# Two adaLN blocks with a selective scan and a mixture of experts: taps broadcast by TensorE, step weights as an outer product, gate rows later, and a new written-out order

## The chip, the cores and the metric

The kernel runs on the 8 cores of one Trainium2 chip, one sequence of the batch per core, with no exchange between the cores. The time is that of the slowest core for one launch, in device microseconds. Before the change it is 319.03 us, the median of 3 runs (317.61 to 320.46). Five engines work side by side, each through its own queue in order, and wait for each other only by semaphores: PE (TensorE, matmuls), ACT (ScalarE, functions by table), DVE (VectorE), POOL (GpSimd), and SP, which only issues DMAs.

## The reference

For each of 8 sequences x of 1024 tokens by 128 channels:

```python
mod = (silu(c) @ wmod).reshape(8, 6, 1, 128)      # sa, ca, ga, sb, cb, gb, gates kept at least 0.25 from 0
# block 0
h = layernorm(x) * (1 + ca) + sa
xc, z = split(h @ W_in)                            # 256 channels each
xc = silu(conv4(xc) + conv_b)                      # causal, per channel, 4 taps
dt_raw, B, C = split(xc @ W_x)                     # 1, 16, 16 columns
dt = softplus(dt_raw @ W_dt + b_dt)                # W_dt is 1 x 256
s[t] = exp(dt * A) * s[t-1] + dt * B * xc          # 256 channels x 16 states
y = (sum over states of s * C + D * xc) * silu(z)
x = x + ga * (y @ W_out)
h = layernorm(x) * (1 + cb) + sb
x = x + gb * (top-2 mixture of 8 experts (128 wide, silu) + gated shared expert)(h)
# block 1: the same frame; a 3-tap conv, 128 channels, 16 states, dt of rank 64,
# the states summed without C (C multiplies the sum), and 8 linear experts with top 2
```

All of it is in fp32.

## The kernel before

**Tiling.** Channels lie on the 128 partitions. The time of block 0 is cut in four chunks of 256 tokens (`E0`), that of block 1 in five (128, 256, 256, 256, 128: `E1`). A state scan needs a pair (channel, state) on each partition: a *pair of scans* p of block 0 covers 32 channels by 4 states on the partitions and 2 more state indices i along the free axis. So a chunk has 16 pairs p (`PC0`), block 0 has 64; block 1 has 8 a chunk and 40 in all (q).

**One pair of block 0.** SP spreads `dt` and `dtx` (dt times x) to four partitions each (`dt_rep0`, `dtx_rep0`, line 659, 8 spreads of each per chunk). ACT makes `da` = exp(A dt), twice 256 columns (`exp0`, L998). DVE makes `u` = dtx times B (`product`, L1198), where `b_rep` holds B, written by PE (`spread_b`, L1513), and runs two scans (`scan0`, L1213). POOL multiplies the states with C (`hc`, L855, into the ring `sums0`), and PE sums over the states for four pairs at once (`sums0`, L1533). C comes over DRAM (`rows0`, `c0`). Rings decouple these: `da0` holds DP0 pairs, `h` holds HP, `sums0` SP0, and `u` 2.

**Ahead of the scans of a chunk.** Statistics and norm (`stats`, `aggr`, `var_eps`, `rstd`, `shift`, `norm`), a transpose (`xnT`, L1453), modulation (`hT`, L945), then the in-projection with the convolution folded in: for each tap a weight matrix `w_conv0` = W_in times the tap, made by POOL (L770) from taps that one DMA broadcasts to all partitions. `xs0` (L1466, L1468) is 8 matmuls of 256 columns and two one-row bias matmuls, then silu on ACT. `xdbl0` (L1489) gives dt_raw, B and C; ACT copies them out; `dtpre0` (L1498, L1500) multiplies dt_raw, one row, with W_dt and adds the bias, four one-row matmuls. Softplus is abs, exp and ln on ACT (L975, L980, L985) and `dt0` on DVE (L1180). POOL makes `dtx` (L839).

**After the scans of a chunk.** `ygate0`, `out0`, `residual0`, the second norm, routing (`route`, 12 small DVE operations), then ten expert halves by pairs (`h1`, `silu_h`, `cb`, `hw0`, `second0`) and `residual_moe0`. Block 1 has `u1` on POOL, `exp1` on ACT (`da1` lies in the PSUM memory of `b_rep` and `u`), `scan1` on DVE (ring `sums1` of SP1 pairs), `sums1` on PE, and at the end `mix1`: 64 DVE operations of 128 columns, one per expert and tile.

**The order** is written out: `PLANNED` gives for each engine the place of every step, and each engine runs its list from the top. A step that waits holds all behind it. `BANKS` gives each use of the four PSUM banks `mm`; `KEEP_WARM` says how many filler matmuls (L1388) go ahead of each such use, 153 in all. At the start PE also runs `WARM` = 12 and `WARM_MORE` = 14 fillers. The weights that only the set-up uses (`first`, `mods`, the tap broadcast, low-rank factors, `gate_sign`) share the memory of `sums0`, so the first `hc` waits for all set-up. Gates: PE makes `gate_rows`, DVE four operations (`gates`, lines 1137 to 1144), POOL folds them into three weight packs (`fold_out0`, `fold_moe0`, `fold_blk1`).

ACT's functions lie in two tables: silu in one, exp and ln in the other. In the order of before there are 46 table loads.

## Time and profile before

| | |
|---|---|
| median of 3 runs | 319.03 us (317.61 to 320.46) |
| the profiled execution | 319.48 us, span 317.8 us (core 7, the slowest of 309.5 to 317.8) |
| PE busy | 260.5 us, 82% (with fillers) |
| DVE busy | 250.4 us, 79% |
| ACT busy | 212.7 us, 67% |
| POOL busy | 171.8 us, 54% |
| DMA queue q1 | 22.07 MB, 27.9% of 16 engines' span |

A group of rows in the profile names line, engine, operation and tiles. Idle time is put down to what ended it (`<-`). A single fp32 matmul shows as two entries ("x8" is four matmuls). The clock column is the granted clock of TensorE as a share of 2.4 GHz; it has two levels, 1.00 and 0.50. A busy PE is a modelled one. "SPq" is SP issuing DMAs.

### The profile page before, as it was taken

Reading aid. Unit: us, or ns where it says so; the run is one execution under the profiler, and the core shown is the slowest. Engines: PE = TensorE matmul, PEld = TensorE weight load, DVE = VectorE, ACT = ScalarE, POOL = GpSimd, SP = SyncE. Lnnn points to the kernel's source line nnn. Section 1 sums busy time; section 2 is a strip of 40 time slices with the busy share of each in tenths; the row PEclk is TensorE's granted clock in tenths of the full one; section 3 lists DMA queues with packets and bytes.
Section 4 is the critical chain, followed back from the end, with each engine's and each line's share of the span. In section 5 each row is a group of like instructions: output and inputs, shape, how many; then the busy total and the mean of one; then the engine's idle time right before and its main releaser. Section 6 shows DMA issues by size and latency. Waiting matters only on the chain.

```text
span 317.8 us, 5234 instructions; the slowest of 8 cores (309.5 to 317.8 us)
## 1 busy us (share of the span) xinstructions
PE 260.5 (82%) x1548; PEld 184.1 (58%) x1548; DVE 250.4 (79%) x581; ACT 212.7 (67%) x466; POOL 171.8 (54%) x230
## 2 busy tenths in 40 slices
PE   7899899996984897898679987769788954888982
PEld 7766776553762575766656776447565633557530
DVE  1120599829499999989999999988789899995486
ACT  3444689439379699799978987498977977505100
POOL 7533199149374654667666556698426779613000
PEclk9995589567599589999999999969799969597597
DMA  5595832370382038012000700010041172000000
GB/s 101 125 253 151 206 78 73 70 194 4 85 193 56 4 87 224 24 52 49 2 1 5 198 3 0 1 37 32 1 110 34 69 181 54 1 2 17 0 18 25
DMA packets 20094, 22.39 MB, mean 70 GB/s; under 512 B 2361, under 2 KB 18145, under 8 KB 19938
## 3 DMA queue, kind: packets, MB, share of 16 engines
q1 hardware_dynamic: 20066, 22.07, 27.9%
q8 instruction: 12, 0.20, 0.3%
q14 instruction: 16, 0.13, 0.1%
HBM read 8.75 MB, written 0.72 MB: 30 GB/s over the span
## 4 chain that ended last, share of the span: by engine, by line
PE 38%; DVE 24%; ACT 14%; issue 9%; DMA 6%; POOL 4%; SPq 3%; DVEq 1%; ACTq 0%; POOLq 0%
DVE h L1213 7%; DVE sums L1229 5%; PE mm L1466 4%; DVE x L1314 4%; PE mm L1533 4%; ACT da L998 4%; ACT L908 3%; PE mm L1614 3%; DMA sums<-in_spread 2%; PE mm L1590 2%; PE b_rep L1513 2%; DVE u L1198 2%; SPq L659 2%; PE mm L1388 2%; PE mm L1498 2%
## 5 line engine op out<-in xcount | busy, mean ns | idle before, releaser
L855 POOL TENSOR_TENSOR sums<-h,c_rep 128x512 f32<-128x512 f32 x64 | 80.8, 1271 | 47.5 <-DVE h L1213 36.8
L1213 DVE TENSOR_TENSOR_SCAN h<-da,carry,u 128x256 f32<-128x256 f32 x96 | 66.8, 733 | 0.5
L998 ACT ACTIVATE da<-dt_rep,pack_mix 128x256 f32<-128x256 f32 x128 | 56.4, 498 | 11.7 <-DVE h L1213 8.6
L1388 PE MATMUL mm<-ident 128*128 128x128 f32 x306 | 43.9, 294 | 2.2 <-ACT h_act L1047 1.1
L1198 DVE TENSOR_TENSOR u<-dtx_rep,b_rep 128x512 f32<-128x512 f32 x64 | 43.6, 687 | 2.1
L1388 PEld LDWEIGHTS mm<-ident 128*128 128x128 f32 x306 | 40.1, 207 | 7.0 <-issue 3.5
L908 ACT ACT_TABLE_LOAD x23 | 29.5, 1283 | 0.4
L890 POOL TENSOR_TENSOR u<-rep 128x256 f32<-128x256 f32 (+1 forms) x24 | 21.8, 931 | 13.2 <-DMA rep<-ddx 6.9
L930 ACT ACTIVATE xn<-x,shift,rstd 128x128 f32<-128x128 f32 x32 | 14.1, 483 | 21.9 <-POOL shift L830 21.8
L1533 PE MATMUL mm<-sums,state_sum 128*32 128x256 f32 x256 | 20.8, 456 | 8.6 <-POOL sums L855 8.6
L1614 PE MATMUL mm<-pack_moe,hw 128*128 128x128 f32 x144 | 21.9, 298 | 5.7 <-DVE hw L1258 4.3
L1614 PEld LDWEIGHTS mm<-pack_moe,hw 128*128 128x128 f32 x144 | 19.4, 206 | 10.4 <-DVE hw L1258 7.4
L1213 DVE TENSOR_TENSOR_SCAN h<-da,u 128x256 f32<-128x256 f32 x32 | 20.1, 671 | 6.6 <-POOL sums L855 6.0
L1590 PE MATMUL mm<-hB,pack_moe 128*128 128x256 f32 x80 | 22.6, 413 | 1.1 <-ACT xs L956 0.6
L890 POOL TENSOR_TENSOR u<-dtx_rep,dt_rep 128x512 f32<-128x512 f32 x16 | 20.2, 1307 | 6.0 <-DVE sums L1229 6.0
L1314 DVE SCALAR_TENSOR_TENSOR x<-mm,comb,x 128x128 f32<-128x128 f32 x64 | 20.0, 346 | 1.9 <-PE mm L1686 0.7
L1229 DVE TENSOR_TENSOR_SCAN sums<-b_rep,carry,u 128x256 f32<-128x256 f32 (+1 forms) x32 | 19.6, 662 | 0.1
L1229 DVE TENSOR_TENSOR_SCAN sums<-u,carry 128x256 f32<-128x256 f32 (+1 forms) x32 | 19.6, 660 | 0.0
L1686 PE MATMUL mm<-pack_blk,hB 128*128 128x512 f32 x32 | 17.6, 667 | 2.2 <-DVE x L1314 1.4
L1546 PE MATMUL mm<-sums,state_sum 128*32 128x256 f32 (+1 forms) x160 | 12.0, 435 | 9.1 <-DVE sums L1229 9.1
L1466 PE MATMUL mm<-hA,w_conv 128*128 128x256 f32 x64 | 18.6, 441 | 0.0
L1533 PEld LDWEIGHTS mm<-sums,state_sum 128*32 128x32 f32 x256 | 7.7, 125 | 18.0 <-POOL sums L855 10.9
(179 smaller groups left out, 505.0 us busy)
## 6 DMA issues: line engine op xcount, KB each, us to landing
dt_rep<-dt SPq DMA_DIRECT2D x32, 128.0 KB, 2.7
dtx_rep<-dtx SPq DMA_DIRECT2D x32, 128.0 KB, 2.7
c_rep<-rows SPq DMA_DIRECT2D x4, 512.0 KB, 3.8
dt_rep<-ddx SPq DMA_DIRECT2D x16, 128.0 KB, 2.8
pack_moe<-in_moe SPq DMA_DIRECT2D x1, 1216.0 KB, 12.1
rep<-ddx SPq DMA_DIRECT2D x16, 64.0 KB, 2.1
dtx_rep<-rows SPq DMA_DIRECT2D x2, 512.0 KB, 3.9
rep<-ddx SPq DMA_DIRECT2D x8, 128.0 KB, 2.7
```

Source lines behind the costliest of these rows:

```text
L855: pool.tensor_tensor(sums0[:, p % SP0, :, 0:n], h[:, p % HP, :, 0:n], v, ALU.mult).then_inc(s_hc, 1)
L890: pool.tensor_tensor(u1[:, q % UP, :, 0:n], b_rows, dtx_k.unsqueeze(1).to_broadcast([P, 2, n]), ALU.mult).then_inc(s_u1, 1)
L908: act.preload_act_table_set("natural_log_exp_and_others")
L998: ins = act.activation(da0[:, p % DP0, i, 0:n], dt_rep[:, c % 2, n * k:n * k + n], ACT.Exp, scale=a0[:, k, s:s + 1])
L1198: dve.tensor_tensor(u[:, p % UB, :, 0:n], dtx_rep[:, c % 2, n * k:n * k + n].unsqueeze(1).to_broadcast([P, 2, n]), b_rep[:, ip, :, 0:n], A ...
L1213: ins = dve.tensor_tensor_scan(h[:, p % HP, i, 0:n], da0[:, p % DP0, i, 0:n], u[:, p % UB, i, 0:n], carry0[:, ring, i:i + 1] if c else 0.0 ...
L1229: ins = dve.tensor_tensor_scan(sums1[:, q % SP1, i, 0:n], da1(q)[:, i, 0:n], u1[:, q % UP, i, 0:n], carry1[:, ring, i:i + 1] if c else 0.0 ...
L1314: ins = dve.scalar_tensor_tensor(out=x[:, i, :], in0=bank_of("expert1", c, hh, i - v.start)[:, D * e:D * e + D], scalar=comb1[:, i, ee:ee ...
L1388: pe.matmul(mm[:, b, 0:P], ident[:], ident[:], start=True, stop=True)
L1466: pe.matmul(v[:, CW * m:CW * m + n], w_conv0[:, k, P * m:P * m + P], hA[:, o:o + n], start=(k == 0), stop=False)
L1533: ins = pe.matmul(v[R * k:R * k + R, CW * m:CW * m + n], state_sum[:], sums0[:, (KPH * b + k) % SP0, i, 0:n], start=False, stop=(ip == IP ...
L1614: ins = pe.matmul(acc[:, D * i:D * i + D], src[:, P * i:P * i + P], w2[:, e, :], start=(e == 0 and i == 0), stop=(e == NE), skip_group_che ...
```

## The change

- **Taps.** The DMA of the taps brings one row of 1024 numbers instead of a broadcast to 128 partitions. PE spreads them over the partitions with a matmul against ones, into the PSUM tile `u` (`conv0_bc`, two matmuls of 512 columns), and DVE instead of POOL makes `w_conv0`, in two operations of 128x512 (`w_conv0`), from PSUM.
- **dt.** `dtpre0` no longer waits for x_dbl. `dt_outer` makes on PE the matrix W_x[:,0] outer W_dt (256x256, two one-row matmuls), DVE copies it to `w_dtf`, and `dtpre0` is two one-row bias matmuls and four matmuls of 128 rows on `xs` itself. `xdbl0` and its copy are still made, for B and C.
- **dtx** is made in two halves on POOL, and each half's spreads wait for that half alone.
- **ACT**: the exp table is loaded ahead of abs, in both softplus steps.
- **Memory and rings.** `sums1` is now the memory of `sums0`, with SP1 8 instead of 6; `da0` holds 8 pairs instead of 6, `h` 6 instead of 4. `first` and the tap row stay in `sums0`'s memory, the rest of the set-up goes to `rep1`'s, so the first spreads and `b1` of block 1 wait for the set-up (`setup_done`), the first eight `scan1` wait for `sums0`, and the first `hc` waits for w_conv0 and `mods_a` alone.
- **Constants** are split in two steps: `sel_b` first, the rest after the first `shift`.
- **Loads**: `conv0` ahead of `x`, `rows` ahead of `mix0`; `x_rest` waits for `x` and no longer for the taps.
- **Orders, banks, fillers**: all new. `WARM` 6 and `WARM_MORE` 2; 111 fillers in `KEEP_WARM`; 48 table loads. The places that moved far are in the lists below: `gates` and `mods_b` on DVE, the three folds on POOL, `gate_rows` and `mods_b` on PE, `xdbl0` and `low_rank` on ACT, `h1` and all of the MoE of chunks 0 and 1.

```diff
-WARM = 12
-WARM_MORE = 14
+WARM = 6
+WARM_MORE = 2
-DP0, DP1 = 6, 4
-HP = 4
-SP0, SP1 = 8, 6
+DP0, DP1 = 8, 4
+HP = 6
+SP0, SP1 = 8, 8
-    for name in ("first", "x", "conv0", "mix0", "rows", "x_rest", "mods", "low", "blk1", "moe0"):
+    for name in ("first", "conv0", "x", "rows", "mix0", "x_rest", "mods", "low", "blk1", "moe0"):
...
     "sp":
-        "rows0": (10, 28, 46, 64),
-        "c0": (27, 29, 47, 81),
+        "rows0": (14, 40, 62, 64),
+        "c0": (27, 45, 63, 81),
...
     "pool":
-        "w_conv0": (5,),
-        "fold_out0": (14,),
-        "fold_moe0": (16,),
+        "fold_out0": (53,),
+        "fold_moe0": (56,),
         "w_conv1": (12,),
-        "fold_blk1": (15,),
+        "fold_blk1": (54,),
-        "dtx0": (13, 25, 36, 56),
+        "dtx0": (13, 14, 23, 24, 39, 40, 51, 52),
...
     "act":
-        "low_rank": (13,),
+        "low_rank": (61,),
-        "xs0": (7, 31, 60, 96),
-        "zs0": (4, 24, 61, 62),
-        "xdbl0": (9, 34, 73, 110),
-        "abs0": (10, 52, 81, 117),
+        "xs0": (4, 26, 76, 101),
+        "zs0": (11, 21, 95, 105),
+        "xdbl0": (12, 55, 118, 125),
+        "abs0": (8, 32, 90, 119),
...
     "dve":
-        "mods_b": (15,),
-        "gates": (16,),
-        "dt0": (14, 48, 74, 125),
-        "ygate0": (71, 140, 220, 301),
-        "residual0": (75, 144, 223, 306),
+        "w_conv0": (4,),
+        "dt_outer": (5,),
+        "mods_b": (120,),
+        "gates": (119,),
+        "dt0": (16, 38, 84, 115),
+        "ygate0": (116, 124, 220, 299),
+        "residual0": (125, 128, 224, 314),
...
     "pe":
-        "mods_b": (14,),
-        "gate_rows": (15,),
-        "low_rank": (11,),
-        "xs0": (5, 6, 18, 19, 20, 22, 24, 25),
-        "xdbl0": (7, 21, 31, 42),
-        "dtpre0": (8, 23, 34, 46),
-        "spread_b": (9, 13, 26, 33, 43, 55, 79, 93),
-        "sums0": (27, 28, 32, 35, 38, 45, 50, 60, 74, 86, 91, 95, 103, 116, 121, 125),
+        "conv0_bc": (2,),
+        "dt_outer": (5,),
+        "mods_b": (45,),
+        "gate_rows": (43,),
+        "low_rank": (14,),
+        "xs0": (6, 7, 16, 17, 25, 26, 28, 29),
+        "xdbl0": (10, 21, 38, 40),
+        "dtpre0": (9, 20, 32, 36),
+        "spread_b": (11, 13, 22, 31, 41, 42, 63, 86),
+        "sums0": (23, 24, 27, 30, 34, 37, 39, 44, 54, 68, 82, 93, 101, 109, 121, 127),
...
-        sums1 = sb("sums1", [P, SP1, 2, CW])
+        sums1 = sums0
...
-                    sp.dma_start(conv0_bc, w["spread"][0:n0].partition_broadcast(P)).then_inc(s_spread, 16)
+                    sp.dma_start(conv0_row, w["spread"][0:n0].unsqueeze(0)).then_inc(s_spread, 16)
...
-                    sp.wait_ge(s_spread, 16)
+                    sp.wait_ge(s_x, 16 * first)
...
+            def w_conv0_():
+                dve.wait_ge(s_first, 16)
+                for k in range(UB):
+                    dve.wait_ge(s_early_pe, k + 1)
+                    dve.tensor_tensor(w_conv0[:, 2 * k:2 * k + 2, :], u[:, k],
+                                      part("w_x_in0").unsqueeze(1).to_broadcast([P, 2, DI]), ALU.mult).then_inc(s_conv0, 1)
+
+            def dt_outer():
+                dve.wait_ge(s_early_pe, UB + 1)
+                dve.tensor_copy(w_dtf[:].rearrange("p m j -> p (m j)"), bank_of("dt_outer")).then_inc(s_conv0, 1)
...
+            def conv0_bc():
+                pe.wait_ge(s_const, N_CONST0)
+                pe.wait_ge(s_spread, 16)
+                for k in range(UB):
+                    pe.matmul(u[:, k].rearrange("p i t -> p (i t)"), ones_row[:, 0:P], conv0_row[:, BANK * k:BANK * k + BANK],
+                              start=True, stop=True).then_inc(s_early_pe, 1)
+
+            def dt_outer():
+                pe.wait_ge(s_rowsld, 16)
+                v = claim("dt_outer")
+                for k in range(H0):
+                    ins = pe.matmul(v[:, DI * k:DI * k + DI], row("w_x0_dt")[:, P * k:P * k + P], row("w_dt0"),
+                                    start=True, stop=True)
+                ins.then_inc(s_early_pe, 1)
...
             def dtpre0(c):
                 n = E0[c]
+                if c == 0:
+                    pe.wait_ge(s_conv0, UB + 1)
                 v = claim("dtpre0", c)
-                pe.wait_ge(s_xdbl0, c + 1)
                 for m in range(H0):
-                    pe.matmul(v[:, CW * m:CW * m + n], row("w_dt0")[:, P * m:P * m + P], xdbl[0:1, c % 2, 0:n],
-                              start=True, stop=False)
-                    ins = pe.matmul(v[:, CW * m:CW * m + n], row("b_dt0")[:, P * m:P * m + P], ones_row[:, 0:n],
-                                    start=False, stop=True)
+                    pe.matmul(v[:, CW * m:CW * m + n], row("b_dt0")[:, P * m:P * m + P], ones_row[:, 0:n],
+                              start=(m == 0), stop=False, skip_group_check=True)
+                pe.wait_ge(s_xs0, c + 1)
+                for m in range(H0):
+                    for k in range(H0):
+                        ins = pe.matmul(v[:, CW * m:CW * m + n], w_dtf[:, k, P * m:P * m + P], xs[:, c % 2, k, 0:n],
+                                        start=False, stop=(k == H0 - 1), skip_group_check=True)
                 ins.then_inc(s_dtpre0, 1)
```

## Rows read from the trace of the kernel before

**Rows 1.** Busy time by stage: us, then busy us of each engine (instructions), clock, DMA.
```profile
0.00:38.27 38.27, 33.48 (x151) 26.34 (x152) 7.33 (x35) 18.69 (x34) 15.36 (x44) 0.82 0.71 166
38.27:208.15 169.88, 143.65 (x892) 101.97 (x891) 152.62 (x288) 131.91 (x267) 104.54 (x114) 0.89 0.27 67
208.15:280.01 71.86, 55.18 (x392) 38.92 (x393) 64.72 (x158) 55.96 (x145) 47.96 (x60) 0.83 0.22 57
280.01:317.80 37.79, 28.22 (x116) 16.87 (x114) 25.70 (x104) 6.13 (x21) 3.92 (x12) 0.82 0.04 12
```

**Rows 2.** Timeline of VectorE: start us, busy us, instruction [idle before <-releaser].
```profile
69.70 1.26 DVE L1213 TENSOR_TENSOR_SCAN h<-da,u 128x256 f32<-128x256 f32 x2 [6.01 <-POOL sums L855]
...
82.77 0.69 DVE L1240 TENSOR_TENSOR y<-mm,zs 128x512 f32<-128x512 f32 x1 [3.38 <-PE mm L1533]
```

**Rows 3.** Busy time of two stretches, and one row of TensorE's timeline.
```profile
24.30:41.30 17.00, 15.92 (x52) 12.09 (x52) 6.40 (x12) 9.68 (x18) 4.82 (x8) 0.50 0.72 169
55.30:68.40 13.10, 13.10 (x47) 7.14 (x49) 7.50 (x13) 4.36 (x12) 1.44 (x2) 0.50 0.50 119
...
57.24 3.78 PE L1466 MATMUL mm<-hA,w_conv 128*128 128x256 f32 x8
```

**Rows 4.** Timeline of the start, and of the page's DMA issues the one of c_rep.
```profile
1.93 5.49 PE L1402 MATMUL u<-ident 128*128 128x128 f32 x24 [1.93 <-POOL soft_eps L735]
...
4.32 0.49 DVE L1160 BATCH_NORM_STATS2 stats<-x 128x6 f32<-128x128 f32 x2 [4.32 <-DMA x<-in_x]
...
5.23 0.15 DVE L1174 TENSOR_SCALAR neg_mean<-mean_var 128x2 f32<-128x2 f32 x1
...
7.99 0.70 POOL L825 TENSOR_TENSOR rstd<-var_eps,neg_half 128x2 f32<-128x2 f32 x1
...
8.77 0.19 POOL L830 TENSOR_TENSOR shift<-neg_mean,rstd 128x2 f32<-128x2 f32 x1
...
10.81 0.86 ACT L930 ACTIVATE xn<-x,shift,rstd 128x128 f32<-128x128 f32 x2
...
11.18 2.80 POOL L770 TENSOR_TENSOR w_conv<-sums 128x256 f32<-128x256 f32 x4
...
12.27 0.56 ACT L945 ACTIVATE hA<-mm,mods 128x256 f32<-128x256 f32 x1 [0.59 <-PE mm L1453]
...
14.03 2.00 PE L1466 MATMUL mm<-hA,w_conv 128*128 128x256 f32 x8
...
22.49 0.69 PE L1498 MATMUL mm<-xdbl,rows 1*128 1x256 f32 x2
...
23.80 1.27 POOL L776 TENSOR_TENSOR w_conv<-pack_blk,u 128x128 f32<-128x128 f32 x3 [3.41 <-DMA pack_blk<-in_blk]
...
24.41 2.07 PE L1513 MATMUL b_rep<-xdbl,sel_b 33*128 33x256 f32 x4
...
24.51 0.60 ACT L975 ACTIVATE dt<-mm 128x512 f32<-128x512 f32 x1 [2.08 <-PE mm L1500]
...
25.13 1.28 ACT L908 ACT_TABLE_LOAD   x1
...
27.75 0.69 DVE L1180 SCALAR_TENSOR_TENSOR dt<-mm,dt 128x512 f32<-128x512 f32 x1 [9.95 <-ACT dt L985]
...
28.47 2.51 SPq L659 DMA_DIRECT2D dt_rep<-dt  x4
...
28.52 1.26 POOL L839 TENSOR_TENSOR dtx<-dt,xs 128x512 f32<-128x512 f32 x1 [3.45 <-DVE dt L1180]
...
31.90 1.70 ACT L998 ACTIVATE da<-dt_rep,pack_mix 128x256 f32<-128x256 f32 x4 [2.95 <-DMA dt_rep<-dt]
...
37.67 0.69 DVE L1144 SCALAR_TENSOR_TENSOR gates<-sums,gates 128x512 f32<-128x512 f32 x1
...
c_rep<-rows SPq DMA_DIRECT2D x4, 512.0 KB, 3.8
```

**Rows 5.** Waits: engine line waited for: us in total, times, longest us.
```profile
ACT L956 <- PE mm L1533: 8.7, 1, 8.7
```

229 lines of the change are left out of this document (122 added, 107 removed), and 126 rows, old and new, of tables (KEEP_WARM, PLANNED).

## The prediction

> **What bounds the kernel now.** I read the busy time of each engine by stage first [rows 1]. Stage one, 0 to 38.27 us, ends where DVE starts its first product of layer 0: DVE is busy 7.33 us of it, so everything there is a chain of latencies. In stage two, to 208.15 us, where the last layer 0 scan ends, DVE is busy 152.62 of 169.88 us; no other engine is above 143.65 (PE, with its fillers). In stage three (to the last scan of layer 1) DVE is busy 64.72 of 71.86 us, in stage four, the tail, 25.70 of 37.79. So time is DVE's own work plus 30.9 us before it has any, 17.26 idle in stage two, 7.14 and 12.09 after. Then the two long holes of stage two [rows 2]: 6.01 us at 69.70, a scan waiting for POOL's product of h, and 3.38 us at 82.77, the first `ygate0` waiting for `sums0`. POOL had been held by PE, which worked through `xs0` for chunks 2 and 3 and then `sums0` at a granted clock of 0.50, that is 1.2 GHz [rows 3]. The other 7.87 us are cracks below 1 us.
>
> The start, in order of time [rows 4]: w_conv0 waits for POOL until 11.18 and ends at 13.98, so the convolution starts at 14.03 and takes 5.2 (twice 2.00 and a one-row bias of 0.6); `dtpre0` begins at 22.49, after x_dbl has gone through PE and ACT; softplus with a table load in its middle (25.13) ends at the DVE operation at 27.75; the steps spread by DMA let the first exp go at 31.90. DVE then still waits: `gates` lies ahead of the first product and ends at 38.36.
>
> **The chain of the start after the change.** PE warms up with 6 matmuls, half of the 5.49 us: 1.93 to 4.7; `mods_a` to about 5.3. `conv0_bc` is two matmuls of 512 columns; four of 256 take 2.00 (at 14.03), so 1.0 each at full clock: first one 6.3, second 7.3. DVE has `mods_a` (to 5.6), statistics (4.32 to 5.38 before, 1.06 long: to 6.7), then two w_conv0 products of 128x512 with an operand in PSUM. No row shows just that; the nearest, also 128x512 with a PSUM operand, is 0.69 [rows 2], so 6.7 to 8.1 (bounds 0.6 to 1.3 each, the upper POOL's price of such a size, 1.26). POOL's rstd and shift took 7.99 to 8.96: now 6.7 to 7.7. From norm to the end of hT it took 10.81 to 12.83: now 7.7 to 9.7. `dt_outer`'s two one-row matmuls of 256 columns stand before `xs0` on PE: 1.0, so `xs0` starts at 10.2, takes the same 5.2, ends at 15.4; ACT's silu, whose table is in, to 15.9 (+0.5).
>
> PE fills with `zs0` (1.0), the two bias matmuls (1.0) and four of 128 rows (2.0): 19.5. That replaces x_dbl, a copy and eight pieces. ACT does three norms (3x0.86, to 18.5) and its table load (1.28, to 19.8), now ahead of the abs. Abs, exp and ln took 24.51 to 27.75 with the load inside, so 1.96 without: 21.8. dt 0.69: 22.4. Four spreads took SP 2.51, 0.63 each: two of dt (to 23.7), then two of dtx; the POOL half, half of 1.26, is done at 23.1 under them. The second dtx spread is issued at 24.3; the second dt spread was issued at 29.1 and used at 31.90, so 2.8 to landing: **first product at 27.1**, 11.2 us earlier. Its B rows are close behind: x_dbl's copy now stands behind ln and a `zs0` with a table load (21.8+1.28+0.6+0.4 = 24.1), then `spread_b` 2.07 at half clock: 26.2. This cover is 0.9 us. On SP, `rows0` waits for that copy and c0 follows twelve more spreads (24.3+0.6+0.3+12x0.63 = 33); landing 3.8 later, 37; POOL's h products start there, and the scan that needs the first of them (h ring of 6) is due at 27.1+6x1.90+0.7 = 39.2. Nothing lost, 0.9 us after POOL's 1.3.
>
> **Stage two.** DVE's own work stays 152.62, plus gates and mods_b, which leave the dead time: four operations of up to 0.69 and 0.3, 2.9, so 155.5. The rings (da 8, h 6) and the later gates take away what made the two long holes: `sums0` is no longer behind `xs0` of chunks 2 and 3, and the h ring forgives two more products. 9.4 us go. I keep the 7.87 of cracks.
>
> What is late next: ACT's queue has `xs0` of chunk 1 between exp of pairs 4 and 5, and softplus of chunk 1 before pair 7. PE reaches that `xs0` after `spread_b` twice, a transpose, `low_rank` and `zs0` (estimates from half-clock pieces of `spread_b`'s size: 0.7, 1.5 and 1.9): 24.1+2.07+0.7+2.07+1.5+1.9 = 32.3. It takes 5.2 at full and 10.0 at half clock (3.78+1.22 per half [rows 3]), done between 37.5 and 42.3; I take 39.0, the clock coming back during it as it did at 41.3 after a stretch of full-height matmuls. Then silu, a table load and two exps (0.6+1.28+0.9) against scan 5 due at 37.3: DVE waits 4.5 (0 with full clock from 24 on, 8 at half, and 3 more at pair 7 there). Chunk 1's x_dbl copy waits behind exp of pair 15 and holds `spread_b` and the first `sums0` on PE; pairs 8 to 13 are covered by the 8 sums buffers, so it costs nothing, with about 2 us in hand. The later `zs0` and `xs0` of chunks 2 and 3 and the MoE of chunks 0 and 1 after pair 35 put 48 table switches in ACT's order where there were 46: 2.6 us by the row of 1.28. ACT had 131.91 us of work here, about 138 now in a stage of 168: hidden. The Trainium skill ("ScalarE: Activation LUTs", What ACT_TABLE_LOAD costs) puts a switch at about 2.66 us with a drain; by it the two would be 5.3, hidden too.
>
> End of stage two: 27.1+155.5+4.5+7.9 = **195.0** instead of 208.15.
>
> **Stages three and four.** The same work in nearly the same order. Scans of layer 1 now write the layer 0 sums' memory, so the first, placed after pair 60's scans, waits for the `sums0` that ends with pair 59's products; a residual, statistics and a pair of scans lie between: nothing. `ygate0` of chunk 3 has two scans fewer ahead of it: up to 1 us. The mix of chunk 1 (16 operations, 5 us) and the statistics of chunk 2 go ahead of the last scan, which can fill holes of stage three and shorten the tail: 0 to 4 gained. Halved dtx, new waits of SP on finished setup, one-row loads: nothing. I take 0, as 109.65 before. Span 195.0+109.65 = 304.7; the profiled execution took 319.48 with a span of 317.8, 1.7 around it: 306.4; it lies 0.45 above the median of the runs: **306 us**.
>
> **Rivals.**
> A, *the forecast*: 301 to 310. 0.55.
> B, *PE stays at 2.4 GHz from 24 us* (one-row matmuls in `dtpre0` halved, and such stood ahead of the fall at 24.3): no wait at scan 5, some of the tail's 4: 299. Against it: PE idles from 20.5 to 24.1 for the copy. 0.12.
> C, *PE at 1.2 GHz in the start*: 26 matmuls of warm-up become 8, and one-row matmuls stand in their place. For it: at 55.30 to 68.40 PE was busy all 13.10 us and still granted 0.50 [rows 3]. Price: `conv0_bc` +2, `xs0` +5.0 less what comes back, `dtpre0` +2: 7, 313. 0.15. The Trainium skill ("TensorE: Matmul & The Clock Gate", What's actually happening) says the default state is throttled and activity releases it; by it the thinner warm-up speaks for C, and the 13.10 us row doesn't agree that activity is enough.
> D, *loads in the way*: w_conv1 on POOL waits for the pack that landed at 23.8 and now stands directly ahead of dtx. I expect it at about 19, since x_rest waits for x and not for the 512 KB broadcast. If not, dtx is at 25.1 and the spreads land behind the loads: 310. 0.05.
> E, *ACT becomes the bound in the MoE of chunks 0 and 1*: one more block like its 8.7 us wait for PE [rows 5], at a moment without slack: 315. 0.08.
> F, *slower*: three such blocks between pairs 36 and 60, because in-order silu_h waits for an h1 that PE does at 1.2 GHz with 111 fillers instead of 153. 306+3x8.7 less slack of 4: 328. It decides when two waits exceed 7 us each. 0.05. For it: stage two was at clock 0.89 only with many fillers; against it: DVE rings are two pairs (4 us) deeper.
> That the change doesn't do what it says has no price of its own: gates can't hold the first product any more, as they stand 100 places later.
>
> Range 297 to 315. About 1% is what a measurement can tell from no change: faster by over 1% is A, B, C, D and a little of E, 0.87; within 1% 0.08; slower 0.05.
>
> **What would show it.** First product at 27 (25 to 31 else steps of the start are wrong; `xs0` longer than 6 us is C); the longest DVE wait near pair 5 or 7, from ACT; no wait of 6 us for POOL's products; DVE work in stage two near 155; end of layer 0's scans near 195; stages three and four together 106 to 110. Wrong if the clock row of 10 to 20 us shows 0.5, if ACT waits for PE over 7 us after pair 36, or if the gain of 13 is given back after layer 0's scans.

## The result, and the profile after

The kernel after takes 329.13 us (median of 4 runs, 327.45 to 330.17), the kernel before on the same chip 319.55: ratio 1.0285, 95% interval 1.0216 to 1.0354. It is slower; the forecast was 306. The profiled execution took 329.95 us, its slowest core (core 1) has a span of 328.0, where before had 317.8.

Busy time by the same four stages as [rows 1], cut at the first product, the last layer 0 scan and the last layer 1 scan (us, then busy us of each engine with instructions, granted clock, DMA):

```profile
0.00:33.89 33.89, 28.51 (x80) 18.48 (x81) 6.64 (x33) 16.94 (x29) 12.88 (x41) 0.96 0.53 138
33.89:216.15 182.26, 149.57 (x864) 104.85 (x862) 156.92 (x293) 131.59 (x273) 104.64 (x117) 0.84 0.27 69
216.15:299.44 83.29, 63.43 (x437) 45.46 (x435) 71.14 (x184) 60.83 (x154) 51.08 (x68) 0.87 0.20 51
299.44:328.00 28.56, 21.41 (x74) 11.40 (x74) 19.78 (x79) 4.28 (x17) 1.22 (x4) 0.79 0.04 12
```

Against [rows 1] the start is 4.4 us shorter (forecast 11.2). Stage two is 12.4 us longer: DVE's work 156.92 (forecast 155.5, before 152.62), its idle time 25.3 (forecast 12.4, before 17.3). Stages three and four together are 111.85 (before 109.65, forecast the same). So 21.1 of the 23.3 us by which the span was missed lie ahead of 216 us: 6.8 in the start, 1.4 in work, 12.9 in idle time.

The timeline of TensorE's start, which answers to the first and the xs0 row of [rows 4] (start us, busy us):

```profile
1.93 2.93 PE L1431 MATMUL b_rep<-ident 128*128 128x128 f32 x12 [1.93 <-POOL ident L750]
...
5.44 3.77 PE L1437 MATMUL u<-sums,ones_row 1*128 1x512 f32 x4
...
10.72 2.07 PE L1444 MATMUL mm<-rows 1*128 1x256 f32 x4
12.72 3.78 PE L1510 MATMUL mm<-hA,w_conv 128*128 128x256 f32 x8
...
17.58 3.69 PE L1510 MATMUL mm<-hA,w_conv 128*128 128x256 f32 x8
```

Eight pieces of `xs0` take 3.78 us where [rows 4] have 2.00 for the same form, and `conv0_bc` 3.77 for a forecast 2.0: TensorE ran at 1.2 GHz up to 21 us. VectorE's long waits after that, in its timeline (in brackets the idle time before the row, and what ended it):

```profile
33.89 0.69 DVE L1225 TENSOR_TENSOR u<-dtx_rep,b_rep 128x512 f32<-128x512 f32 x1 [5.10 <-DMA dtx_rep<-dtx]
...
85.68 0.69 DVE L1205 SCALAR_TENSOR_TENSOR dt<-mm,dt 128x512 f32<-128x512 f32 x1 [6.27 <-ACT dt L998]
...
110.14 0.69 DVE L1162 TENSOR_SCALAR rep<-mm 128x512 f32<-128x512 f32 x1 [1.49 <-PE mm L1477]
...
114.65 0.16 DVE L1149 COPY mods<-mm 128x6 f32<-128x6 f32 x1 [1.92 <-PE mm L1468]
114.85 2.31 DVE L1151 TENSOR_SCALAR mods<-mods 128x3 f32<-128x3 f32 x1
...
120.63 0.69 DVE L1269 TENSOR_TENSOR y<-mm,zs 128x512 f32<-128x512 f32 x1 [1.38 <-PE mm L1605]
```

The two holes of [rows 2] are gone, and not only from the slowest core: over the eight cores the wait for POOL at pair 12 falls from 2.7 to 0 and that of the first `ygate0` from 2.8 to 0 in the mean. Four other waits stand on the slowest core: 6.27 for the softplus of chunk 2, 1.49 and 1.92 for the matmuls of gates and mods_b, 1.38 (3.62 on core 2) for `out0`, at the second `ygate0`; besides, an instruction on 128x3 elements that lasts 2.31 us.

**One core is a poor witness here.** So I summed DVE's timeline over the cores for each kernel: start of the first product, DVE's busy time behind it, its idle time behind it, and the core's end (means in us; about 2 us from DVE's last instruction to the end complete each row). In some executions part of the cores have a lower granted clock (near 0.79) and end later: the rows leave these cores out, times and ratios are those of the executions that are not slowed as a whole, e4, e8, e10, f3 and g2 had too few of those for a ratio, and those of e5, e6 and f4 still have such cores in them.

```
kernel                  first product   work    idle    end
before                  36.5            243.1   31.7    313.2
after                   32.4            246.7   41.0    322.0
e1_warm                 32.2            245.4   41.5    321.0
e2_gates_early          33.0            243.1   42.3    320.4
e3_xdbl_early           32.1            246.3   42.6    322.9
e4_old_order            42.7            243.2   33.4    321.3   (6 cores)
e5_old_gates_loop       34.6            248.0   40.2    324.7   (4 cores)
e6_hT_early             32.5            246.0   43.9    324.3   (4 cores)
e7_fold_later           32.0            245.8   42.8    322.5   (6 cores)
e8_fillers              33.4            247.6   52.3    335.3
e9_start_gates          33.0            242.9   42.6    320.4
e10_old_start           31.9            243.2   44.1    321.0   (4 cores)
e11_old_rings           33.3            243.3   44.2    322.8
e12_dt0_later           33.0            246.2   44.6    325.8
f1_after_two_taps       32.3            246.3   41.6    322.1
f2_before_two_taps      36.6            243.3   34.7    316.5
f3_before_bias_act      38.9            242.7   28.0    311.6
f4_after_best           31.5            243.1   42.0    318.6   (4 cores)
g1_no_out0_fillers      31.3            242.7   38.2    314.2
g2_before_bias_gates    36.1            242.8   26.5    307.4   (2 cores)
```

From before to after: 4.1 us gained at the start, 3.6 lost in work, 9.3 in idle time; together 8.8, as the ends say. The idle time by what it stood ahead of (all cores, before to after): `dt0` 0.8 to 5.3, `hw0` and the shared expert 1.8 to 5.1, `gates` and `mods_b` 0 to 1.4, `scan1` 0.6 to 1.4, layer 0's scans 3.0 to 1.6, `ygate0` 2.8 to 3.3; a wait of the tail changes its name from the residual (5.1 to 1.4) to `mix1` (1.2 to 4.9).

By place, before to after: 4.3 to 3.4 up to the end of pair 15, 5.4 to 9.4 from there to the end of pair 35, 3.7 to 9.6 to the last layer 0 scan, 7.4 to 11.1 to the last layer 1 scan, 10.9 to 7.4 behind it. So the largest part of the idle time that was added, 5.9 us, lies in pairs 36 to 63, where the new order has the MoE of chunks 0 and 1, in ten to twelve waits a core of at most 1.9 us each, where before has four or five of at most 0.44. No experiment below takes it away: this stretch idles 9.2 to 10.8 us in all their kernels with the new order (17.1 in e8) and 3.7 to 5.5 in all with the old. The largest of VectorE's waits there on core 1, by what ended them (us in total, times, longest):

```profile
DVE hw L1287 <- PE mm L1648: 2.0, 4, 0.8
DVE total L1385 <- ACT sg L1043: 1.2, 1, 1.2
DVE h_act L1294 <- ACT h_act L1063: 1.2, 2, 0.7
DVE hw L1287 <- ACT h_act L1063: 1.1, 1, 1.1
```

### The profile page after: what moved, and what is told of

Same layout as the page of the kernel before. It is cut to its first block and busy times, and to the rows that moved or that the text cites. A ratio compares the mean times of both kernels' runs of the same rounds, so it can differ in the third digit from the quotient of the medians.

```text
span 328.0 us, 5066 instructions; the slowest of 8 cores (318.8 to 328.0 us)
## 1 busy us (share of the span) xinstructions
PE 262.9 (80%) x1452; PEld 180.2 (55%) x1452; DVE 254.5 (78%) x584; ACT 213.7 (65%) x468; POOL 169.8 (52%) x230
## 5 line engine op out<-in xcount | busy, mean ns | idle before, releaser
L1011 ACT ACTIVATE da<-dt_rep,pack_mix 128x256 f32<-128x256 f32 x128 | 55.6, 498 | 16.0 <-DVE h L1240 14.1
L1417 PE MATMUL mm<-ident 128*128 128x128 f32 x222 | 33.2, 305 | 0.0
L1417 PEld LDWEIGHTS mm<-ident 128*128 128x128 f32 x222 | 30.9, 219 | 1.8 <-issue 0.9
L902 POOL TENSOR_TENSOR u<-rep 128x256 f32<-128x256 f32 (+1 forms) x24 | 21.9, 922 | 17.3 <-DVE sums L1258 12.7
L1662 PE MATMUL mm<-pack_moe,hw 128*128 128x128 f32 x144 | 22.7, 305 | 6.3 <-DVE hw L1287 5.7
L1638 PE MATMUL mm<-hB,pack_moe 128*128 128x256 f32 x80 | 24.4, 439 | 2.3 <-ACT h_act L1060 1.7
L1510 PE MATMUL mm<-hA,w_conv 128*128 128x256 f32 x64 | 20.2, 469 | 0.0
L1561 PE MATMUL b_rep<-xdbl,sel_b 33*128 33x256 f32 x32 | 12.4, 532 | 9.2 <-ACT xdbl L981 9.2
L1638 PEld LDWEIGHTS mm<-hB,pack_moe 128*128 128x128 f32 x80 | 16.1, 222 | 5.6 <-ACT h_act L1060 2.3
```

The costliest lines, as they stand in the source:

```text
L902: pool.tensor_tensor(u1[:, q % UP, :, 0:n], b_rows, dtx_k.unsqueeze(1).to_broadcast([P, 2, n]), ALU.mult).then_inc(s_u1, 1)
L1011: ins = act.activation(da0[:, p % DP0, i, 0:n], dt_rep[:, c % 2, n * k:n * k + n], ACT.Exp, scale=a0[:, k, s:s + 1])
L1417: pe.matmul(mm[:, b, 0:P], ident[:], ident[:], start=True, stop=True)
L1638: ins = pe.matmul(v[:, CW * k:CW * k + n], w1[:, 2 * j + k, :], hB[:, A0[c]:A0[c] + n], start=True, stop=True)
L1662: ins = pe.matmul(acc[:, D * i:D * i + D], src[:, P * i:P * i + P], w2[:, e, :], start=(e == 0 and i == 0), stop=(e == NE), skip_group_che ...
```

## The experiments

**e1_warm.**
```diff
-WARM = 6
-WARM_MORE = 2
+WARM = 12
+WARM_MORE = 14
```


> The kernel after with WARM 12 and WARM_MORE 14 instead of 6 and 2, as before the change. Both theories: the clock rises near 7 us instead of 21, xs0 of chunk 0 takes 5.2 us instead of 9.2, and the first product starts at 27 to 29 us instead of 33.9. Theory clock (the time was lost because TensorE runs at 1.2 GHz): the 5 to 6.8 us stay to the end, 322 to 324 us. Theory orders (the time is lost where the new orders put an operation in front of work that is ready): the early gain is spent again in the waits at 79 and 115 us, which grow, 325 to 329 us.


Measured: 326.3 us, ratio 1.020 (1.016 to 1.025). The clock rose at 5 to 8 us. On core 4 it did not fall again before 25 us; TensorE's timeline there:

```profile
6.48 1.98 PE L1428 MATMUL u<-sums,ones_row 1*128 1x512 f32 x4
8.39 3.39 PE L1441 MATMUL b_rep<-ident 128*128 128x128 f32 x28
...
12.99 2.00 PE L1501 MATMUL mm<-hA,w_conv 128*128 128x256 f32 x8
```

`conv0_bc` takes 1.98 and `xs0` 2.00 per half: the clock was the cause of the doubled rows. But the first product comes at 30.1 on that core and at 32.2 in the mean, not at 27 to 29, because the 14 matmuls of `warm_more` now hold the first transpose to 11.6 (13.6 on core 1). From the first `xs0` matmul to the first product core 4 needs 17.1 us; the prediction had 16.9 (10.2 to 27.1). That chain was right in its length, its beginning and its clock were not. As the start gained only 0.2 us in the mean, e1 does not decide between the two expectations of where a gain would go.

**e2_gates_early.**
```diff
-pe: gate_rows 43, mods_b 45     dve: gates 119, mods_b 120
+pe: gate_rows, mods_b behind xdbl0(0)     dve: gates, mods_b behind dt0(0)
```


> The kernel after with gate_rows and mods_b on TensorE directly behind x_dbl of chunk 0, and mods_b and gates on DVE directly behind dt of chunk 0, in the 5.1 us in which DVE waits for the spread of dtx; nothing else moves. Theory orders: the 2.9 us of gates, the waits of 1.5 and 1.9 us for them and the 2.1 us by which one of them was held up next to POOL's fold leave pairs 32 to 34, first product at most 1 us later, 321 to 323 us. Theory clock: the waits at 115 us are TensorE's lateness and reappear under another name, 326 to 329 us.


Measured: 326.4 us, ratio 1.019 (1.013 to 1.026). Work behind the first product falls by 3.6 us and the waits for gates and mods_b go, but the scans ahead of pair 8 and `ygate0` wait 1.8 and 1.7 longer and the start is 0.6 later. 2.7 us of the hoped 7 arrive.

**e3_xdbl_early and e6_hT_early.**
```diff
-act: xdbl0(1) 55
+act: xdbl0(1) behind softln0(1)
```


> The kernel after with one task moved: ScalarE's copy of x_dbl of chunk 1 from place 55, behind the exp of pair 15, to directly behind the softplus of chunk 1. TensorE stood still 5.8 us for that copy. Theory orders: TensorE comes to dtpre0 of chunk 2 some 5 us earlier and DVE's wait of 6.3 us for dt0 of chunk 2 shrinks below 1.5, 323 to 325 us. Theory clock: TensorE's half speed from 52 to 65 us sets the moment and the wait stays above 4 us, 327 to 329 us.


Measured: 331.7 us, ratio 1.034 (1.026 to 1.043): above what either expectation had. TensorE no longer waits for the copy, but next for hT of chunk 2, and it runs at half clock (core 2):

```profile
60.75 3.75 PE L1501 MATMUL mm<-hA,w_conv 128*128 128x256 f32 x8 [3.69 <-ACT hA L948]
```

e6 moves hT of chunks 2 and 3 (places 64, 65) there as well:


> The kernel after with three tasks moved on ScalarE: x_dbl of chunk 1, hT of chunk 2 and hT of chunk 3 directly behind the softplus of chunk 1 (from places 55, 64 and 65). In e3_xdbl_early TensorE, freed of the one wait, stood 3.7 us for hT of chunk 2 instead. Theory orders: xs0 of chunks 2 and 3 and so dtpre0 of chunk 2 are done 5 to 8 us earlier, DVE's wait for dt0 of chunk 2 (5 to 7 us in e3_xdbl_early) falls below 1, 322 to 325 us. Theory clock: TensorE's half speed gives the wait back for 3 us or more, 327 us or more.


Measured: 333.3 us, ratio 1.039 (1.022 to 1.055). The wait for dt0 of chunk 2 does shrink, to 0.9 to 1.1 us on seven of the eight cores (5.6 on core 5; 3.1 to 6.7 in the kernel after), about as the expectation of the orders had it. But the three tasks stand ahead of exps, layer 0's scans wait 4.7 instead of 1.6, and the time did not fall: the half clock did not hold that wait, and the freed wait was not free.

**e4_old_order.**
```diff
 sp, act, dve, pe, pool: the order of the kernel after up to the first product
+then the order of the kernel before, with its BANKS, KEEP_WARM, WARM 12, WARM_MORE 14
+dve: scan1(0) behind scan0(60)   pool: u1(3) behind hc(60)
```


> The new operations in the old orders: the code of the kernel after, with its order up to the first product, and from there the orders, banks, fillers and warm-up of the kernel before (gates and mods_b ahead of the first product, the MoE from pair 18 on; only the first scans of layer 1 and one u1 stand later, since they now write the memory of layer 0's sums). Theory orders: the first product comes at 29 to 33 us instead of 38.3 and stages two to four take what they took before or a little less with the deeper rings, 309 to 315 us. If the new operations, the shared memory or the deeper rings cost the time, 320 us or more.


Measured: ends at 321.3. The first product is at 42.7, not at 29 to 33, as `mods_b` holds DVE for 10 us: TensorE reaches it late. My expectation of the start was wrong, but from there to the end this kernel takes 278.6 us against 276.7 before and 289.6 after (table). This measure flatters e4. Its first product comes 10 us later than that of the kernel after, which gives TensorE and ScalarE a lead (0.5 us of idle time up to the end of pair 7), and e10, the same orders with an early start, needs 289.1. Behind pair 7 the idle time is 31.1 before, 32.9 in e4, 35.1 in e10 and 38.0 after. So with the old orders the new operations, the shared memory and the rings cost 2 to 4 us there, the new orders 3 to 5 more, and the gates that they put there 3.6 us of work.

**e5_old_gates_loop.** e4 with
```diff
+pe: mods_b, gate_rows behind xs0(1,1)   dve: mods_b, gates behind scan0(5,1)
+pool: folds behind hc(11), hc(13), hc(22)   WARM_MORE = 4
```


> The old orders with the new operations once more, but with the hold-up of e4_old_order taken away: gate_rows and mods_b on TensorE behind xs0 of chunk 1, mods_b and gates on DVE behind the scans of pair 5, POOL's three folds between h products 11 and 22, WARM 12 and WARM_MORE 4 (14 held the first transpose up by 4 us). Theory orders: the first product comes at 29 to 31 us, and from there to the end it takes the 279 us of e4_old_order plus the 2.9 us of the gates: span 311 to 314, time 313 to 317 us, faster than the kernel before. If the gates in the loop cost more than their work, or TensorE's clock falls for want of warm-up, 319 us or more.


Measured: 336.7 us, ratio 1.048 (1.027 to 1.069). The first product came at 34.6 (with 4 matmuls of warm_more the clock fell at 9 to 11 us and came back at 16 or later, on all eight cores), work rose by 4.8 us for gates and mods_b, which take 2.8 where nothing runs beside them (e4: 0.69, 0.69, 0.43, 0.69, 0.17, 0.17), and idle time by 6.8. The last gates operation shows why the work is dearer there (VectorE of core 5; POOL's h products run from 43.80 without a gap):

```profile
49.07 1.64 DVE L1163 SCALAR_TENSOR_TENSOR gates<-rep,gates 128x512 f32<-128x512 f32 x1
```

**e7_fold_later.**
```diff
-pool: fold_blk1 54
+pool: fold_blk1 behind hc(36)
```


> The kernel after with POOL's fold_blk1 behind the h product of pair 36 instead of ahead of that of pair 32, so that it no longer runs beside DVE's mods_b. If POOL's 128x1024 product holds DVE's tiny tensor_scalar (2.31 us for 128x3), that instruction takes 0.2 us as elsewhere; if it is long for another reason, it stays near 2.3. The time changes by 1 to 3 us at most, 326 to 329 us, by what the h product of pair 32 was late.


Measured: 329.5 us, ratio 1.026 (1.011 to 1.041). Neither side exactly: on core 0 the instruction lasts 0.71 us, because another product of POOL is there now (VectorE, then POOL, of one timeline each):

```profile
105.51 0.71 DVE L1142 TENSOR_SCALAR mods<-mods 128x3 f32<-128x3 f32 x1
...
105.48 0.72 POOL L794 TENSOR_TENSOR pack_mix<-pack_mix,gates 128x256 f32<-128x256 f32 x1 [2.24 <-DVE gates L1160]
```

It ends with POOL's product at 106.2. In the kernel after, POOL's row was

```profile
114.79 2.34 POOL L820 TENSOR_TENSOR pack_blk<-pack_blk,gates 128x1024 f32<-128x1024 f32 x1
```

and the instruction of VectorE went from 114.85 to 117.16, to POOL's end at 117.13. On cores where no product of POOL is under way it takes 0.17. So it is held up by POOL. The end moved by no more than the noise (322.5 against 322.0, and a time of two executions): moving one fold shows no gain by itself.

**e8_fillers.** KEEP_WARM is the larger number of the two kernels at every bank use.


> The kernel after with more fillers: for each use of a bank the larger number of filler matmuls of the kernels before and after, 210 in all instead of 111. Theory clock: the mean granted clock rises from 0.86 and the waits for TensorE at dt0 of chunk 2, ygate0 of chunk 1 and in the MoE shrink, 323 to 326 us. Theory orders: TensorE is late because of what it waits for, the fillers stand in its way or change nothing, 328 to 332 us.


Measured: ends at 335.3, 13 us later than the kernel after, idle time 52.3. The mean clock rose only from 0.86 to 0.87, and the added fillers stand in front of work. On core 4, where the clock is 0.898, TensorE's and VectorE's timelines have

```profile
189.15 2.05 PE L1409 MATMUL mm<-ident 128*128 128x128 f32 x16 [2.50 <-ACT combT L1041]
...
191.87 0.69 DVE L1279 TENSOR_TENSOR hw<-h_act,mm 128x512 f32<-128x512 f32 x1 [3.33 <-PE mm L1640]
```

TensorE waits for ScalarE, then fills for 2 us while VectorE waits for the `cb` behind. The theory that the time is lost for want of fillers is refuted.

**e9_start_gates.** The kernel after with e2's moves, WARM 12 and WARM_MORE 8.


> The kernel after with the start mended: WARM 12 and WARM_MORE 8, and gate_rows, mods_b and gates in DVE's wait for the spread of dtx as in e2_gates_early. The parts add: the first product at 30 to 31.5 us (one core of e1_warm whose clock never fell had 30.1), DVE's work behind it 243 us as in e2_gates_early, its idle time 41 to 42 us as in both: span 315 to 316, time 320 to 322 us. If instead TensorE's chain bounds pairs 8 to 34, what the start gains is lost again at dt0 of chunk 2 and ygate0 of chunk 1, which then wait over 6 and over 4 us in the mean, and the time is 325 us or more.


Measured: 324.8 us, ratio 1.027 (1.019 to 1.035). The parts do not add: the work falls by 3.8 us, but the first product is at 33.0 and the idle time is 42.6. On core 5 the product waits 1.53 us for `spread_b`, which now stands behind `gate_rows` and `mods_b` on TensorE (4.2 us of them at half clock).

**e10_old_start and e11_old_rings.** e4 with
```diff
+pe: gate_rows behind xdbl0(0)   dve: gates behind dt0(0), mods_b behind scan0(2,1)
+pool: fold_blk1 behind hc(16)   WARM = 12, WARM_MORE = 8
```


> The old orders (as in e4_old_order) with the start of e9_start_gates: gate_rows directly behind x_dbl of chunk 0, gates in DVE's wait for the spread of dtx, mods_b on DVE behind pair 2, WARM 12 and WARM_MORE 8. If the parts add: first product 31 to 32 us, work behind it 243.5, idle 36 (e4_old_order): span 310 to 312, as before the change or up to 1 us less, time 316 to 319 us. If TensorE's chain is the bound up to pair 34, the mean idle time of DVE grows to 42 us or more and the time is 323 us or more.


Measured: ends at 321.0, as e4 (321.3), although the first product is 10.8 us earlier; the idle time is 10.7 us larger, 8.5 of it ahead of layer 0's scans. In VectorE's timeline of core 5:

```profile
45.68 2.42 DVE L1234 TENSOR_TENSOR_SCAN h<-da,u 128x256 f32<-128x256 f32 x4 [4.14 <-ACT da L1005]
...
51.80 1.26 DVE L1234 TENSOR_TENSOR_SCAN h<-da,u 128x256 f32<-128x256 f32 x2 [3.11 <-issue]
```

and ahead of that in ScalarE's:

```profile
42.22 0.60 ACT L968 ACTIVATE zs<-mm 128x512 f32<-128x512 f32 x1 [4.57 <-PE mm L1516]
```

ScalarE stands in front of `zs0` of chunk 1, for which TensorE is not ready, with the exps of pairs 4 to 6 behind it. TensorE is at half clock from 29.0 to 42.6 on this core. The end of pair 35 is at 132.7 in e4 and 134.8 here: of the 10.8 us that the start gained, 8.5 are idle time again by the end of pair 7 (9.0 us of it against 0.5).

e11 sets DP0 back to 6 and HP to 4.


> e10_old_start with the old rings: da 6 and h 4 buffers instead of 8 and 6. If the deeper rings are what takes DVE's wait of 3 to 6 us for POOL's products of h away, that wait returns between 55 and 62 us (3 us in the mean over the cores) and the time is 2 to 3 us above e10_old_start. If they only move the wait to ygate0 and hw0, the two kernels agree within 1 us.


Measured: 330.5 us, ratio 1.043 (1.034 to 1.051); idle time 44.2 against 44.1. The wait for POOL at pair 12 returns, 0.84 us on every core against none in e10, and the end does not show it: the six cores whose first product comes by 34 us end at 318.5 to 326.0, 318.8 to 326.1 in e10. In these orders, which have idled 9.0 us ahead of pair 12, the deeper rings are worth nothing; for the new order no run has them set back.

**e12_dt0_later.**
```diff
-dve: dt0(2) 84     pool: dtx0(2) 39, 40
+dve: dt0(2) behind scan0(24,1)     pool: dtx0(2) behind hc(23)
```


> The kernel after with one operation of DVE and its two of POOL moved: dt of chunk 2 behind the scans of pair 24 instead of pair 21, dtx of chunk 2 behind the h product of pair 23. Theory orders: the wait of 5.3 us (mean over the cores) before dt0 of chunk 2 goes, as TensorE delivers in time for the new place, and the time falls by 4 to 5, to 324 to 325 us. If TensorE's and ScalarE's chain is the bound in pairs 8 to 34, the same idle time turns up before scans of pairs 22 to 32 or at ygate0, and the time stays at 328 to 330 us.


Measured: 329.0 us, ratio 1.038 (1.030 to 1.045). The wait for dt0 of chunk 2 is gone on all cores and one of 2.7 stands at chunk 3 (all of `dt0` 3.6 instead of 5.3), while gates wait 2.4 and scans 3.3: idle time 44.6. On core 0:

```profile
104.00 0.69 DVE L1196 SCALAR_TENSOR_TENSOR dt<-mm,dt 128x512 f32<-128x512 f32 x1 [2.69 <-ACT dt L989]
...
109.00 0.69 DVE L1153 TENSOR_SCALAR rep<-mm 128x512 f32<-128x512 f32 x1 [2.36 <-PE mm L1468]
```

**f1_after_two_taps and f2_before_two_taps.** These leave part of the computation out.
```diff
-                for k in range(TAPS0):
+                for k in range(2 if c else TAPS0):
```


> The kernel after with part of the computation left out: the convolution of chunks 1 to 3 uses two of its four taps, 12 matmuls of 256 columns fewer on TensorE (6 us at full clock, 11 at half), everything else as it was. Theory chain: up to pair 35 TensorE and ScalarE hand work to each other at their own pace, and DVE's waits (dt0 of chunk 2, ygate0, gates) are what is left of it; then the end of pair 35 comes 4 to 9 us earlier and the time falls to 321 to 325 us. Theory orders (each wait is a misplaced operation of DVE's order): only the wait for dt0 of chunk 2 shrinks, by 3 to 5 us, and the end by less than 2, 327 us or more.

> The same two taps left out of the kernel before. If TensorE's chain bounds the kernel before up to pair 35 as well, the mean end of pair 35 (130.4 us) comes 4 to 8 us earlier and the time falls by as much, to 311 to 315 us against 318 to 320. If DVE's own work bounds it, as the prediction had it, only the holes of the slowest cores close: 1 to 3 us.


Measured: f1 328.3 us, ratio 1.027 (1.017 to 1.038); f2 321.4 us, ratio 1.010 (1.002 to 1.019), slower with less work. In f1 pair 35 ends 3.0 us earlier (121.0 against 124.0), and at the end nothing is left of it. In f2 pair 35 ends 1.5 us later.

This does not show that TensorE is no bound, as the edit did not lighten TensorE over the run. The granted clock is lower with the matmuls left out: 0.847 for 0.868 in the mean of f2's cores, 0.841 for 0.861 in f1's, and TensorE's busy time is 260.1 for 257.5 us and 255.0 for 255.8. From the first product to the end of pair 35 f2's TensorE is busy 81.3 us for 81.6, and the wait for POOL at pair 12, which stands behind TensorE's `xs0` and `sums0`, grows from 2.7 to 4.2. In f1 the same stretch has 69.9 for 74.9, and pair 35 is 3.0 us earlier; behind it the clock is lower (0.82 for 0.88 in stage three) and the idle time 3.3 us longer. Core 1 from 50 to 70 us in the kernel before, in f2 and in f3, which follows (us, then TensorE, its weight loads, VectorE, ScalarE, POOL, clock, DMA):

```profile
50.00:70.00 20.00, 17.62 (x92) 10.31 (x92) 16.00 (x27) 13.57 (x31) 11.82 (x10) 0.83 0.50 125
50.00:70.00 20.00, 19.40 (x71) 10.41 (x69) 13.48 (x23) 10.54 (x23) 8.97 (x9) 0.59 0.54 132
50.00:70.00 20.00, 16.93 (x102) 11.00 (x102) 18.87 (x32) 17.18 (x40) 14.53 (x13) 0.95 0.54 131
```

The softplus ahead of dt0 of chunk 2 in f1 (core 2, ScalarE):

```profile
73.60 0.60 ACT L979 ACTIVATE dt<-mm 128x512 f32<-128x512 f32 x1 [2.00 <-PE mm L1539]
74.23 0.63 ACT L984 ACTIVATE dt<-dt 128x512 f32<-128x512 f32 x1
74.77 0.89 ACT L1002 ACTIVATE da<-dt_rep,pack_mix 128x256 f32<-128x256 f32 x2
75.56 0.61 ACT L989 ACTIVATE dt<-dt 128x512 f32<-128x512 f32 x1
```

It begins when TensorE's `dtpre0` lets it, after 2.00 us of waiting, and two exps stand inside it. VectorE was ready for dt0 at 74.59 and waited 1.62; the exps are about 0.8 of that.

**f3_before_bias_act and f4_after_best.** The bias of the convolution goes from eight one-row matmuls to ScalarE:
```diff
+                for m in range(H0):
+                    ins = act.activation(xs[:, c % 2, m, 0:E0[c]], bank_of("xs0", c)[:, CW * m:CW * m + E0[c]], ACT.Silu,
+                                         bias=part("conv_bc")[:, m:m + 1])
```


> The kernel before with the bias of layer 0's convolution added by ScalarE: xs0's silu is two activations of 128x256 with a bias column instead of one of 128x512, and the eight one-row matmuls of 256 columns (0.69 us each at full, 1.22 at half clock) leave TensorE. 5.5 to 8 us less on TensorE, 2 of them ahead of the first product, and 0.8 us more on ScalarE. Theory chain: 3 to 5 us faster, ratio 0.985 to 0.99. If TensorE is not the bound, only the start gains 1.3 us and the ratio is 0.995 to 1.0.


Measured: spans of 308.5 to 313.7 and 315.5 us in one execution (the kernel before 317.2 to 320.4 on that chip). Idle time falls by 3.7 us, the wait of layer 0's scans from 3.0 to 0.2, although the start is 2.4 later. Here TensorE did become lighter: 74.9 us busy for 81.6 from the first product to the end of pair 35, at a mean clock of 0.862 for 0.868, and the wait for POOL at pair 12 is gone on all cores. So in the kernel before that wait hangs on TensorE's time in this stretch, both ways: f2 lengthened it, f3 took it away. One execution is no ratio.

f4 is e9 with the bias on ScalarE.


> e9_start_gates with the bias of the convolution added by ScalarE as in f3_before_bias_act. From e9_start_gates (ratio 1.027) theory chain expects 4 to 6 us less, ratio 1.010 to 1.015; if TensorE is not the bound, the start alone gains 1.3 us, ratio 1.02 to 1.025.


Measured: 325.7 us, ratio 1.023 (1.017 to 1.030), at the edge of what "TensorE is not the bound" expected; the four cores of the table end 1.8 us ahead of e9's, 1.5 of it the start. Its largest wait, in VectorE's and TensorE's timelines of core 3:

```profile
106.11 4.26 PE L1411 MATMUL mm<-ident 128*128 128x128 f32 x20
110.21 1.06 PE L1598 MATMUL mm<-pack_mix,y 128*128 128x128 f32 x8
...
111.41 0.69 DVE L1263 TENSOR_TENSOR y<-mm,zs 128x512 f32<-128x512 f32 x1 [4.19 <-PE mm L1598]
```

Ten fillers run ahead of `out0` of chunk 0 while its y2 has been written since 103.9, and `ygate0` of chunk 1 must not overwrite y2 before `out0` has read it.

**g1_no_out0_fillers.**
```diff
-KEEP_WARM at out0(0) 10, at out0(1) 3     pool: fold_out0 53
+KEEP_WARM at out0(0) 0, at out0(1) 0      pool: fold_out0 behind hc(7)
```


> f4_after_best without the 13 fillers that stand ahead of out0 of chunks 0 and 1 on TensorE, and with POOL's fold_out0 behind the h product of pair 7. In f4_after_best DVE waits 4.2 us for out0 of chunk 0 before ygate0 of chunk 1 (they share one y2), and 4.3 us of that is the ten fillers that start when y2 is about ready. If this wait is a placed one, ygate0's mean idle time falls from 5.0 to below 2 and the time by 3 to 4 us, ratio 1.010 to 1.015. If the time is again handed on to a later wait, as in e3, e6, e12 and f1, ygate0's wait falls all the same, and the ratio stays at 1.02 or more.


Measured: ratio 1.006 (1.000 to 1.012). The mean end is 314.2, that of f4's four cores 318.6. `ygate0` waits 1.8 instead of 4.9, the idle time falls from 42.0 to 38.2. This wait was a placed one and its price came back in full, 4.4 us where 3 to 4 were expected; fold_out0 moved with it, so the share of each is not separated. The same rows on core 2:

```profile
101.30 2.08 PE L1598 MATMUL mm<-pack_mix,y 128*128 128x128 f32 x8
...
103.51 0.69 DVE L1263 TENSOR_TENSOR y<-mm,zs 128x512 f32<-128x512 f32 x1 [1.01 <-PE mm L1598]
```

Even at half clock (2.08 for what took 1.06) `out0` without fillers is faster than with them.

**g2_before_bias_gates.** f3 with
```diff
-pe: xnT(0,1), low_rank, xnT(0,2), spread_b(0,1), mods_b, gate_rows
+pe: low_rank, gate_rows, xnT(0,1), mods_b, spread_b(0,1), xnT(0,2)
-dve: mods_b, gates
+dve: gates, mods_b
```


> f3_before_bias_act with TensorE's low_rank and gate_rows directly behind the first spread_b, then one transpose, mods_b and the second spread_b, and DVE's gates ahead of mods_b: nothing new in the loop, the gates only no longer the last thing ahead of the first product. First product at 33 to 36 us instead of 38.9 (mean of f3_before_bias_act). If the start's gain stays, spans of 307 to 310 and a ratio of 0.975 to 0.985; if it is handed on, DVE's idle time behind it grows from 28 to 31 us or more and the ratio is 0.99 to 1.0.


Measured: the two cores of the table end at 306.4 and 308.4, first product 36.1 (f3 38.9) and idle time 26.5 (f3 28.0): on these two the start's gain stays. That it beats the kernel before is likely by these cores and not shown.

## Why the prediction was wrong, step by step

**The first product at 27.1: wrong by 6.8 us on the profiled core, 5.3 in the mean.** Two terms failed. `xs0` was put at 10.2 and began at 12.7, since `conv0_bc` (3.77 for 2.0) and `dt_outer` (2.07 for 1.0) were priced at full clock, and the two fillers of `warm_more`, 1.22 us ahead of the first transpose, had no price. And `xs0` was priced at 5.2 and took 9.2. That is rival C, priced at 7: the prediction named its reason, 26 matmuls of warm-up become 8, and gave it 0.15. e1 shows on core 4 that with the old warm-up the same rows take 1.98 and 2.00. Here the Trainium skill was right and I gave it too little: "TensorE: Matmul & The Clock Gate", What's actually happening, has the throttled state as the default and activity as what releases it; the trace agrees on the first, with 3.78 us for pieces that take 2.00. On the second, the clock of this core rose at 21.1 us, when TensorE had been busy without a gap since 1.93. The rest of the chain held: 16.9 forecast, 17.1 measured in e1 on core 4, at full clock up to 25.2 us. Rival D did not occur: w_conv1 ran at 19.09, ahead of dtx.

**Work of stage two 155.5: 156.9, short by 1.4.** The 2.9 for gates and mods_b had the right kinds and no neighbour: beside POOL's fold a 0.17 us instruction takes 2.31, on three of the eight cores (0.37 or 0.71 on the others). The Trainium skill ("SBUF — State Buffer", Who interferes with whom) says that VectorE and GpSimd share a port pair: a `tensor_scalar` can run in a two-port mode, in which the engine that issues first has the pair for its whole instruction and the other is blocked, and a VectorE instruction with two SBUF inputs contends with a GpSimd instruction that reads SBUF. The rows agree: the 2.31 of the kernel after and the 0.71 of e7 end with POOL's instruction, and the 1.64 of e5 (core 5) is the one gates operation with two SBUF inputs, while those with an operand in PSUM keep their 0.69.

**The early wait 4.5: 2.7 on the profiled core, 3.0 in the mean of the cores.** Too long, and right in kind. Of the 2.7, 0.7 stand at scan 5, where all of it was put, and 1.55 at dt0 of chunk 1, which had been priced only for half clock.

**"9.4 us go" with the deeper rings and the later gates: right that they go, wrong in size.** They were read off the slowest core, [rows 2]. In the mean of the cores they were 5.4 us, and they did go. Which edit took them away is open: with the rings set back (e11) 0.84 of the wait for POOL returns, and f3 removes it with the old rings. What was missed is who comes next: `ygate0` waits as long as before, but the one of chunk 1, because y2 is held by ten fillers and `out0` (1.3 to 3.7 us here, 4.2 in f4, 1.0 in g1).

**"I keep the 7.87 of cracks", and nothing else: the largest miss.** Stage two has 25.3 us idle against a forecast 12.4. I looked for what is late next at pairs 5 and 7 and stopped there. The softplus of chunk 2 (6.27), the matmuls of gates and mods_b (3.4), `out0`, the routing and `hw0` came after it. That each is an operation set closer behind its maker than before fits these rows; runs show it for the gates (e2) and, through the fillers, for `out0` (g1). In the mean of the cores the 9.3 us of added idle time are 3.1 up to pair 35, 5.9 in pairs 36 to 63 and 0.2 behind them, and the 5.9 no run takes away. Moving gates 100 places later made them wait for TensorE twice, which had been priced as work alone. Behind pair 7 the old orders with the new operations (e4, e10) idle 3 to 5 us less than the new one and do 3.6 us less work, as gates and mods_b come earlier.

**Stages three and four 109.65: 111.85.** Nearly right in the sum.

**Rival F** had the time, 328, and not the mechanism: three blocks of 8.7 us in the MoE. Its place was partly right, with 5.9 us of idle time added in pairs 36 to 63, but on the profiled core no wait after pair 36 exceeds 3.3 us. Fewer fillers (111 for 153) was its reason, and e8 with 210 was the slowest kernel of all.

**What stays open.** The edits that took one wait away in the new order (e3, e6, e12) or lightened TensorE up to pair 35 (f1) moved idle time and not the end, while g1's gave its price back. I can say afterwards which wait was placed (a filler in front of ready work), but no run shows why pair 35 ends at 132.7 to 136.3 us in the old orders (e4, e10, e5) whether the first product is at 32 or at 43. TensorE's time is not excluded, as f3 gained where it fell and f2 did not lower it. ScalarE's order, which stands before zs0 of the next chunk with exps behind, is what the rows of e10 point to; no run takes it away. And no run touches the 5.9 us of pairs 36 to 63.

## What to carry to other kernels

Price a moved operation as its work, plus the wait for its makers at the new place, plus what runs beside it: gates and mods_b, 2.9 us moved out of dead time, cost 3.6 in work and 1.4 in waits, and back in the start they cost 0.6 (e2). Before you promise that a hole will close, look whether it stands on all cores, and who is the next to be late, all the way down the order and not only at its start. Before you call an engine no bound because leaving work out changed nothing, look whether its busy time fell: in f2 the clock took it back. A filler is work of its queue: ten of them in front of a ready `out0` cost about 4 us, and taking them out, with the bias moved off TensorE, the gates put back into the start and a longer warm-up, took the ratio from 1.029 to 1.006.
